# Two gathered expert passes: the experts' tables are loaded behind the first four gathers

## The diff under test

One wait is added on SyncE, ahead of the tables' loads: they are issued only when the gather of tile 3, the last of the first group, has landed. `gathered[k]` is the semaphore that the gather of ring slot k raises by 16. Both gathered expert passes have a prologue, so both get the wait; nothing else differs.

```diff
                     @block.sync
                     def _(sp):
                         if prologue and loop == "edges":
+                            sp.wait_ge(gathered[GROUP - 1], 16)
                             prologue(sp, sem["small_loaded"], sem["large_loaded"], sem["down_loaded"])
 
                         over(sp, lambda i, k: None)
```

## What the kernel has to compute

```python
for l in range(L):
    agg = jax.ops.segment_sum(h[src], dst, num_segments=N) / deg
    logits = jnp.concatenate([h, agg], axis=-1) @ router_W[l] + router_b[l]
    vals, idx = jax.lax.top_k(logits, TOPK)
    gates = jax.nn.softmax(vals, axis=-1)
    gate_dense = jnp.zeros_like(logits).at[rows, idx].set(gates)
    weak = jax.nn.relu(jnp.einsum('nh,ehf->nef', agg, weak_W[l]) + weak_b[l])
    sh = jax.nn.relu(jnp.einsum('nh,ehf->nef', agg, strong_W1[l]) + strong_b1[l])
    strong = jnp.einsum('nef,efh->neh', sh, strong_W2[l]) + strong_b2[l]
    experts = jnp.concatenate([weak, strong], axis=1)
    moe = jnp.einsum('ne,neh->nh', gate_dense, experts)
    conf = jax.nn.sigmoid(h @ conf_W[l] + conf_b[l])
    h = h + conf * moe
return h @ W_out + b_out
```

## Baseline

| | |
|---|---|
| time, median of 3 runs | 6584.48 us |
| profiled execution: time | 6594.72 us |
| profiled execution: span | 6592.9 us |
| TensorE matmul busy | 5967.3 us, 91% |
| VectorE busy | 4048.9 us, 61% |
| GpSimd busy | 2524.4 us, 38% |
| mean granted TensorE clock | 0.883 |

### Profiler output for the unedited kernel

How to read it: one execution, slowest core, us unless ns; L and a number is a source line. 1 busy time by engine, 2 the same in 40 slices (tenths; PEclk the granted TensorE clock), 3 DMA queues, 4 the chain that set the end, 5 groups by cost and what they waited for, 6 DMA issues and landing times. The chain is left out here.

```text
span 6592.9 us, 135113 instructions
## 1 busy us (share of the span) xinstructions
PE 5967.3 (91%) x44527; PEld 4783.6 (73%) x44527; DVE 4048.9 (61%) x11270; ACT 2803.0 (43%) x7367; POOL 2524.4 (38%) x2576
## 2 busy tenths in 40 slices
PE   3999995999999799999989999978888887999999
PEld 1555554777777688888778888865666665989998
DVE  6777764666666466666556666656766675555544
ACT  3555542333433233333234444434544544554444
POOL 0000000000000577777567777747777774000000
PEclk6999997999999899999999999995555555999999
DMA  5444346555553666666566666645555555777776
GB/s 144 137 127 130 106 132 211 172 192 177 179 170 128 180 187 187 186 186 186 150 193 189 194 189 191 188 131 145 147 148 147 151 149 162 253 237 248 247 261 224
DMA packets 745657, 1163.80 MB, mean 177 GB/s; under 512 B 247969, under 2 KB 571077, under 8 KB 742914
## 3 DMA queue, kind: packets, MB, share of 16 engines
q1 hardware_dynamic: 550786, 590.39, 28.7%
q0 software_dynamic: 147392, 438.33, 23.9%
q10 hardware_dynamic: 46784, 126.44, 5.4%
HBM read 982.50 MB, written 172.42 MB: 175 GB/s over the span
## 5 line engine op out<-in xcount | busy, mean ns | idle before, releaser
L571 POOL DMA_INDIRECT ring<-parts,src_idx x1664 | 1628.2, 978 | 649.6 <-issue 467.4
L571 POOL DMA_INDIRECT ring<-rows_yh,src_idx x832 | 828.8, 996 | 316.2 <-issue 241.5
L2724 PE MATMUL agg_ps<-worked,halved 128*128 128x448 f32 x4060 | 865.8, 371 | 10.8 <-DVE halved L2950 8.9
L2724 PEld LDWEIGHTS agg_ps<-worked,halved 128*128 128x128 f32 x4060 | 759.5, 190 | 74.0 <-issue 9.0
L1220 PEld LDWEIGHTS hid<-agg,big 128*128 128x128 f32 x6272 | 739.9, 192 | 39.8 <-issue 35.4
L1220 PE MATMUL hid<-agg,big 128*128 128x128 f32 x6272 | 757.1, 276 | 0.0
L1111 ACT ACTIVATE strong<-hid,s_b 128x128 f32<-128x128 f32 x1568 | 447.8, 369 | 642.0 <-PE hid L1220 636.2
L2868 ACT CAST worked<-acc 128x1344 fp32r<-128x1344 f16 x294 | 386.2, 1314 | 378.9 <-PE agg_ps L2724 348.2
L2959 DVE CAST worked<-acc 128x1792 fp32r<-128x1792 f16 x294 | 320.8, 1094 | 300.8 <-PE agg_ps L2724 290.8
L695 DVE TENSOR_TENSOR acc<-acc,sums 128x128 f32 x416 | 120.2, 289 | 580.3 <-PE sums L725 450.6
L768 PE MATMUL by_target<-ring,onehot_w 128*64 128x129 f32 x1664 | 410.7, 428 | 67.5 <-ACT onehot_w L618 67.2
(11 more groups left out here) (457 smaller groups left out, 11106.3 us busy)
## 6 DMA issues: line engine op xcount, KB each, us to landing
acc<-adj SPq DMA_DIRECT2D x392, 784.0 KB, 5.1
rows_ring<-halves SPq DMA_DIRECT2D x98, 896.0 KB
adj<-big ACTq DMA_DIRECT2D x7, 5488.0 KB
adj<-acc ACTq DMA_DIRECT2D x7, 5488.0 KB
relb<-rel_rows ACTq DMA_DIRECT2D x106, 256.0 KB
ring<-parts,src_idx POOLq DMA_INDIRECT x1664
parts<-cut SPq DMA_DIRECT2D x98, 192.0 KB, 1.9
hp<-parts SPq DMA_DIRECT2D x98, 192.0 KB
```

What stands on the lines that cost most here:

```text
L571: nc.gpsimd.indirect_dma_start(ring[:, k, 0:YH] if edge_net else ring[:, k, :], None, table, bass.IndirectOffsetOnAxis(ap=src_idx[:, i * R ...
L2724: ins = nc.tensor.matmul(ps[:, 0:HALF_COLS], rows_in[:, c, k * per + s, :], sheet[:, s * HALF_COLS:(s + 1) * HALF_COLS], start=(k == first ...
```

## Expected

The prediction took TensorE to bound a gathered expert pass once block 0 begins, its entry set by the tables' queue. Delays of 7.5 us (agg, l = 1) and 4.5 us (fold, l = 2) added to 6584.48 gave 6596 us, range 6583 to 6608.

## Measured

The kernel with the wait took 6597.32 us (median of 14 runs), the kernel before 6577.8 us (14 runs), so the medians lie 19.5 us apart. One execution of before took 10341.05 us and one of after 7050.92 us; the ratio leaves such disturbed runs out.

The account below looks back on a forecast made before the run.

Parts of the forecast that it names:

- TensorE bounds the pass once block 0 has begun: Middle of pass l = 1: TensorE busy 800.00 of 800 us, so earlier gathers or a fuller ring don't shorten that stretch.
- the first group's sums: Start of pass l = 1: these sums come some 3 us sooner, but TensorE only waits longer after them.
- The wait ends 3.8 us after the fourth gather is issued: Start of pass l = 1: fourth gather issued at 2184.28, wait ends about 2188.1, tables and hp start some 8.7 us later.
- A little comes back: Pass l = 1: first four gathers no longer share DMA engines with the tables; agg 5 to 9 us later, likeliest 7.5.
- In the second pass the fold: Pass l = 2: late down weights hold it 5 to 6 us, less about 2.5 of tile waits; 3 to 7, likeliest 4.5.
- The sum: Both passes: 7.5 + 4.5 = 12 us on 6584.48, giving 6596 us, just under 0.2% more.
- Within 0.2%: Whole kernel: time changes by no more than 0.2%, chance 0.55; slower by over 0.2% had 0.40, faster 0.05.
- The rival that was named: Undisturbed order moves tables and first gathers faster, fold meets no tile waits: about 3 us back, 6581 us; no separate chance.

## Afterwards

### Why the prediction had the direction right and the size near, and was wrong in two of its steps

**Main cause.** The added wait moves every transfer on SyncE's queue in the first part of a gathered expert pass by 8 us, and TensorE can't begin the expert work, which keeps it full for the rest of the pass, before the last of them have landed. The very last are the rows of the first block of nodes (`h`, `rdeg`, `hp`); in the second pass the large expert tables stand right ahead of them and are late as well. In the first pass agg of block 0 (the mean of the neighbours' rows, made on VectorE and held by the same loads) moved from 39.8 to 48.9 us after the first gather, and TensorE's wait for `hp` grew from 3.7 to 13.1 us; in the second, agg moved from 39.6 to 46.9. 9.2 + 7.1 = 16.3 us by the lengths of the passes, about 16 us (0.25%, interval 0.17 to 0.33) by the timed runs. With these rows put ahead of wait and tables, and the wait kept, the kernel took 6580.71 us, a ratio of 1.0004 to before (0.9994 to 1.0013). Against the kernel after, the gain lies in the first pass, where TensorE's first matmul with the large tables moved from 49.6 to 37.4 us after the first gather. In the second it only moved from 48.0 to 47.6, because it then waited for the last of the tables, which landed at 47.6.

**TensorE bounds the pass once block 0 has begun, so neither earlier gathers nor a fuller ring help: right.** It is busy 800 of 800 us in the middle of the first pass before and after, and from agg on the rest of that pass took 1101.5 and 1101.7 us. The fourth tile was in use 3.8 us sooner (some 3 were forecast for the first group's sums), but by the 24th the lead was down to 0.35 us, so the gathers were not sooner where it would have counted either.

**The wait ends 3.8 us after the fourth gather is issued, so tables and rows start 8.7 us later: near.** It ended 3.1 and 3.5 us after that issue in the two passes; the shift of the tables was 8.0 us in the first pass and 8.4 in the second.

**A little comes back, since the first gathers no longer share the DMA engines, so agg is 5 to 9 us late, likeliest 7.5: the direction of this correction was wrong.** It was 9.1 us. During the wait the DMA engines are only 41% busy, and from the first table to agg they needed 41.7 us at a busy share of 0.99, against 40.6 at 0.95 before. Room that was left empty early wasn't given back: GpSimd issues a gather every 1.25 us as long as the ring has room, so those done ahead were replaced by others, 34 in the later stretch against 32.

**In the second pass the fold (of the output weights into the down weights, on TensorE) is what is held, 5 to 6 us less 2.5 us of waits for tiles, with the rows as a possible addition, 3 to 7 us in all, likeliest 4.5: this step failed.** The fold did begin 4.6 us later, and 2.6 us of waits for tiles did vanish inside it. But 1.8 us more came back because TensorE ran less of it at the low clock (a mean of 0.72 in its first part, 0.59 before), which the forecast had at nothing, and so it ended 38.5 us after the first gather against 38.4. What held the pass was again the end of SyncE's queue: the last table landed at 44.9 us and not 34.7, agg started at 46.9 and not 39.6, held by block 0's rows, and TensorE was idle for 8.91 us behind the fold. That idle stretch also let the clock fall. The granted clock of TensorE, in the windows view, was full (1.00, that is 2.4 GHz) from 3350 to 3370 us before. After, the window from 3360 to 3370 us reads (length, busy PE, PEld, DVE, ACT, POOL, clock, DMA share, GB/s)

```profile
3360.00:3370.00 10.00, 1.09 (x11) 0.93 (x11) 1.79 (x3) 0.01 (x1) 7.57 (x8) 0.65 0.93 319
```

a mean of 0.65, and the first four matmuls with the large tables took 3.38 us and not 1.94. The Trainium skill, "TensorE: Matmul & The Clock Gate", section "What's actually happening", has it that "the default state is throttled, and activity releases the throttle"; this trace agrees. The loss of 1.4 us does not show in the rest of the pass: from agg on it took 1085.7 us before and 1085.5 after.

**The sum.** 12 us were forecast, 16 measured, both terms being low (7.5 for 9.2, 4.5 for 7.1). That the second came so near was partly luck too: the delay it was made of, that of the fold, was made up, and another stood in its place. The time named, 6596 us, is close to the 6597.32 us measured, but partly by luck: it was reckoned from 6584.48 us, and in more runs the kernel before took 6577.8. Within 0.2% was called the likeliest case, and by the ratio it was just beyond; the chance of that had been put at 0.40.

**The rival that was named, tables and gathers that disturb each other so much that parting them moves both faster: it fell.** The price follows the length of the wait. With the wait on the first gathered tile in place of the fourth, the tables started 4.2 us later than before, agg came 5.3 and 5.6 us later in the two passes, and the kernel took 6587.35 us, about 8 us more than before (interval 1 to 14). With the wait on the twelfth, the tables started 18 us later, agg came 17.6 and 14.1 us later, and the kernel took 6610.34 us, about 30 us more (20 to 41).

**What stays open.** In the second pass, with block 0's rows in front and no wait, the last table landed 9.8 us later after the first gather than in the kernel before; 5.0 us of that is SyncE taking longer to issue the same tables, and why it does isn't shown. Nor is the scatter of some 6 us between profiles in the length of the second pass explained.

### What to carry to other kernels

When a load is put off to let something else go first, look at what stands last on the same queue and who needs it, not at the load that was moved: here the wait was meant for tables, and the rows of the first block behind them paid. If the DMA engines are going to be full until that last transfer lands, all or most of the delay comes out at the end: tables 8.0 us late and agg 9.1 in the first pass, 8.4 and 7.3 in the second. A fuller buffer in front of an engine is worth nothing while the engine waits for another operand.

### What the runs showed that was not expected

- With only gathers in flight, the DMA engines were 0.41 busy over 7.25 us (116 GB/s); with the tables beside them 0.99 and 318 GB/s. The limit of the gathers was GpSimd, at 1.25 us each, and not the transfers.
- Order on the queue beat the amount: three loads of 128, 64 and 192 KB, moved ahead of the wait and the tables, took agg in the first pass from 48.9 to 36.9 us after the first gather, while the tables began about as late as in the kernel after. In the second pass it gained nothing that counts, since the tables themselves landed last.
- A delay can be made good inside a stage that alternates between two sources: the fold began 4.6 us late and ended 0.1 us late, with 2.6 us fewer waits for tiles and 1.8 us less busy time at a higher mean clock.
- When the ring was full, GpSimd stopped gathering, and tables and rows were through sooner in the second pass: 36.6 us from the first table to agg with the wait on the twelfth tile (26 gathers in that stretch), 39.3 us with the wait on the fourth (32).
